# Cross attention on TensorE: the first tile of each group of attention weights transposed by DMA in 16-bit halves

### What does this kernel compute?

```python
# x (8, 100, 128), ctx (8, 1444, 128), all float32; 16 heads of 64; fc_w (1024, 128)
qh = (x @ W_qs).reshape(8, 100, 16, 64)
kh = (ctx @ W_ks).reshape(8, 1444, 16, 64)
vh = (ctx @ W_vs).reshape(8, 1444, 16, 64)
attn = softmax(einsum('bqhd,bkhd->bhqk', qh, kh) / 8.0)
out = einsum('bhqk,bkhd->bqhd', attn, vh).reshape(8, 100, 1024) @ fc_w + fc_b
y = out + x
return (y - mean(y)) * rsqrt(var(y) + 1e-5) * ln_g + ln_b
```

### What does the change do?

The first tile of each group (tiles 0, 3, 6 and 9; in the first batch only 3, 6 and 9) is no longer transposed on TensorE. Its 1536 columns of exponentials are worked on in four parts of 384 columns. GpSimd copies each part so that all low 16-bit halves stand before all high ones (768 16-bit columns), SP issues a DMA transposition of the part into one of three buffers, and GpSimd joins the halves again into float32. VectorE rounds the parts 0 and 1 to wt_hi two steps on; parts 2 and 3 are rounded by ScalarE three steps on (by VectorE in the last group). GpSimd takes the remainders (wt_lo), apart from the one of the stacked last block, which VectorE takes. The splitting of the context on GpSimd is set between these. One product slot moves from tile 12 to tile 9, the loop over the batches 4 to 6 is unrolled in the program, and some buffers share memory. The diff is cut to its core.

```diff
-PRODUCT_SLOTS = [4, 4, 4, 5, 3, 4, 4, 4, 4, 3, 3, 2, 4]
+PRODUCT_SLOTS = [4, 4, 4, 5, 3, 4, 4, 4, 4, 4, 3, 2, 3]
...
+PARTS = 4
+PS = SLOTS // PARTS
+TURNED_BUFS = 3
...
+    def by_dma(kind):
+        return [group.start for group in GROUPS if kind or group.start]
+    def by_pe(kind):
+        return [t for t in range(TILES) if t not in by_dma(kind)]
...
+        turned_halves = [sb(f"turned{i}", [P, 2 * PS, P], U16) for i in range(TURNED_BUFS)]
+        joined = [sb(f"joined{i}", [P, PS, P]) for i in range(PARTS)]
+        halves = [part[:, :, :].rearrange("p s r -> p (s r)").bitcast(U16) for part in joined]
...
+        def high_done(n, p):
+            return (dma_hi_done, n * 2 + p + 1) if p < 2 else (dma_late_hi_done, n * 2 + p - 1)
+        def batches(body):
+            for b in range(B - 1):
+                body(b, min(b, LOOP))
             body(B - 1, LAST)
...
+            def turn_parts(n):
+                for p in range(PARTS):
+                    sp.wait_ge(halved, n * PARTS + (p + 1))
+                    if n * PARTS + p >= TURNED_BUFS:
+                        sp.wait_ge(joined_done, n * PARTS + p + 1 - TURNED_BUFS)
+                    sp.dma_start_transpose(turned_halves[(n * PARTS + p) % TURNED_BUFS][:, :, :], halves[p])\
+                      .then_inc(turned_done[p], 16)
             def body(b, kind):
                 for t in range(TILES):
+                    if t in by_dma(kind):
+                        turn_parts(dma_tile(b, kind, t))
...
+            def halve(b, n, t, p):
+                last_chunk = (P * PS * (p + 1) - 1) // (CS * P)
+                pool.wait_ge(exp_done, b * NC + (CHUNKS * t + last_chunk + 1))
+                if n:
+                    pool.wait_ge(dma_lo_done, (n - 1) * PARTS + p + 1)
+                    if p == PARTS - 1:
+                        pool.wait_ge(dma_rest_done, n)
+                words = weights[:, t % 2, P * PS * p:P * PS * (p + 1)].bitcast(U16)
+                pool.tensor_copy(halves[p].rearrange("p (h k) -> p h k", h=2), words.rearrange("p (k h) -> p h k", h=2))\
+                    .then_inc(halved, 1)
+            def join(n, p):
+                pool.wait_ge(turned_done[p], (n + 1) * 16)
+                words = joined[p][:, :, :].rearrange("p s r -> p (s r)").bitcast(U16)
+                source = turned_halves[(n * PARTS + p) % TURNED_BUFS]
+                pool.tensor_copy(words.rearrange("p (k h) -> p h k", h=2),
+                                 source[:, :, :].rearrange("p (h s) r -> p h (s r)", h=2)).then_inc(joined_done, 1)
+            def low_part(n, g, p):
+                count = min(PS, FULL - PS * p)
+                slots = slice(PS * p, PS * p + count)
+                pool.wait_ge(*high_done(n, p))
+                pool.tensor_tensor(wt_lo[g % 2][:, slots, 0:P], joined[p][:, 0:count, :],
+                                   wt_hi[g % 2][:, slots, 0:P].bitcast(F32), ALU.subtract).then_inc(dma_lo_done, 1)
...
+                for t in by_dma(kind):
+                    n, g = dma_tile(b, kind, t), group_of(t)
+                    halve(b, n, t, 0)
+                    halve(b, n, t, 1)
+                    if g > 1 or (g and not first):
+                        low_part(n - 1, g - 1, 2)
+                        low_part(n - 1, g - 1, 3)
+                    halve(b, n, t, 2)
+                    halve(b, n, t, 3)
+                    if g == 1 and not first:
+                        context_halves(b, 2, first)
+                    join(n, 0)
+                    join(n, 1)
+                    if g == 0:
+                        context_halves(b, 0, first)
+                    join(n, 2)
+                    join(n, 3)
+                    if g == 0:
+                        context_halves(b, 1, first)
+                    low_part(n, g, 0)
+                    low_part(n, g, 1)
+                    if g == NG - 1:
+                        low_part(n, g, 2)
+                        low_part(n, g, 3)
...
+                        if kind or g > 1:
+                            n = dma_tile(b, kind, GROUPS[g - 1].start) if g else dma_tile(b, kind, 0) - 1
+                            if s % PS == 0:
+                                pe.wait_ge(dma_lo_done, n * PARTS + (s // PS + 1))
+                            if s == FULL:
+                                pe.wait_ge(dma_rest_done, n + 1)
...
-                        transpose_weights(t, c)
+                        if t not in by_dma(kind):
+                            transpose_weights(t, c)
...
+                    if t in by_dma(kind) and g and t - 3 in by_dma(kind):
+                        n = dma_tile(b, kind, t - 3)
+                        for p in (2, 3):
+                            act.wait_ge(joined_done, n * PARTS + (p + 1))
+                            act.activation(wt_hi[(g - 1) % 2][:, PS * p:PS * p + PS, 0:P], joined[p][:, :, :], ACT.Copy)\
+                               .then_inc(dma_late_hi_done, 1)
...
+                            if tile - 2 in by_dma(kind) and c == 0:
+                                act.wait_ge(halved, dma_tile(b, kind, tile - 2) * PARTS + PARTS)
...
+                        if t in by_dma(kind):
+                            return
...
+                    def high_part(tile, p):
+                        n, of = dma_tile(b, kind, tile), group_of(tile)
+                        dve.wait_ge(joined_done, n * PARTS + (p + 1))
+                        dve.tensor_scalar(wt_hi[of % 2][:, PS * p:PS * p + PS, 0:P], joined[p][:, :, :], 1.0, None,
+                                          ALU.mult).then_inc(dma_hi_done if p < 2 else dma_late_hi_done, 1)
...
+                    if t - 2 in by_dma(kind):
+                        high_part(t - 2, 0)
+                        high_part(t - 2, 1)
+                    if t == TILES - 1:
+                        high_part(GROUPS[g].start, 2)
+                        high_part(GROUPS[g].start, 3)
...
+                    if t - 3 in by_dma(kind):
+                        n, there = dma_tile(b, kind, t - 3), group_of(t - 3)
+                        dve.wait_ge(*high_done(n, PARTS - 1))
+                        both = wt_hi[there % 2][LOW, FULL, 0:P]
+                        dve.tensor_tensor(both, joined[PARTS - 1][LOW, PS - 1, :], both.bitcast(F32), ALU.subtract)\
+                           .then_inc(dma_rest_done, 1)
```

More of the change, by code:

```diff
@@ L21 @@
 F32R = mybir.dt.float32r
+U16 = mybir.dt.uint16
 ALU = mybir.AluOpType
@@ L105, in cross_attention, with turns, turn, turned @@
     NC = CHUNKS * TILES
+    def by_dma(kind):
+        return [group.start for group in GROUPS if kind or group.start]
+    def by_pe(kind):
+        return [t for t in range(TILES) if t not in by_dma(kind)]
+    def turns(kind):
+        return CHUNKS * len(by_pe(kind))
+    def turn(kind, t, c):
+        return CHUNKS * by_pe(kind).index(t) + c
+    def turned(b, kind, n):
+        return n if kind == 0 else b * turns(1) + (turns(0) - turns(1) + n)
+    def dma_tile(b, kind, t):
+        before = by_dma(kind).index(t)
+        return before if kind == 0 else b * len(by_dma(1)) + (len(by_dma(0)) - len(by_dma(1)) + before)
     QBLOCKS = HEADS // QG
@@ L204, in cross_attention @@
         q_lo = sb("q_lo", [P, TILES * P], F32R)
-        weights = sb("weights", [P, 2, P * FULL + STACK])
+        weights = sb("weights", [P, 2, P * SLOTS])
+        turned_halves = [sb(f"turned{i}", [P, 2 * PS, P], U16) for i in range(TURNED_BUFS)]
+        joined = [sb(f"joined{i}", [P, PS, P]) for i in range(PARTS)]
+        halves = [part[:, :, :].rearrange("p s r -> p (s r)").bitcast(U16) for part in joined]
         wt_hi = [sb(f"wt_hi{i}", [P, SLOTS, group_rows(2 + i)], F32R) for i in range(2)]
@@ L213, in cross_attention @@
         recip_rows = sb("recip_rows", [P, P * len(GROUPS[-1])])
-        attended = sb("attended", [P, ROWS])
+        merged_at = nc.sbuf_base
         A = sb("A", [P, HEADS, P])
+        attended = nc.alloc_sbuf_tensor_at("attended", [P, ROWS], F32, offset=merged_at)
         M = sb("M", [P, HEADS, P])
@@ L237, in cross_attention @@
         squared = sb("squared", [Q, P])
-        z = sb("z", [Q, B, P])
+        z = x_in
         var = sb("var", [Q, B])
@@ L270, in cross_attention @@
         wt_lo_done = sem("wt_lo_done")
+        halved, joined_done = sem("halved"), sem("joined_done")
+        turned_done = [sem(f"turned_done{i}") for i in range(PARTS)]
+        dma_hi_done, dma_late_hi_done = sem("dma_hi_done"), sem("dma_late_hi_done")
+        dma_lo_done, dma_rest_done = sem("dma_lo_done"), sem("dma_rest_done")
         pv_done = sem("pv_done")
@@ L460, in body @@
                         load_queries(b + ahead, n, LOOP if kind in (3, LOOP) else kind + ahead)
-            batches(sp, body)
+            batches(body)
             sp.wait_ge(result_ready, B - 1)
@@ L478, in _ @@
                 pool.memset(part[:, ROWS:TILES * P].bitcast(F32), 0.0).then_inc(filler_set, 1)
+            for i in range(2):
```

(94 more changed lines are left out.)

### What does the profiler show before the change?

The page is one execution under the profiler, slowest core; times in us unless marked ns, Lnnn a source line. Parts: engine busy times, 40 slices in busy tenths (PEclk is TensorE's granted clock), DMA queues, the critical chain, the costliest instruction groups (busy, mean ns, idle before and its releaser), DMA issues.

```text
span 641.5 us, 11718 instructions
## 1 busy us (share of the span) xinstructions
PE 626.4 (98%) x3870; PEld 556.2 (87%) x3870; DVE 486.6 (76%) x1059; ACT 439.2 (68%) x1129; POOL 74.2 (12%) x93
## 2 busy tenths in 40 slices
PE   8989998999999999999999999999999999999997
PEld 7778877899889998898888988889888988889886
DVE  4768877778878788777887688777887687876884
ACT  3767776757777677666777577776776677766771
POOL 5230001400022000210004000130002100040000
PEclk9999999999999999999999999999999999999999
DMA  6021255332424224162310312120120311100001
GB/s 193 23 63 28 63 134 120 92 106 64 89 66 107 75 55 113 43 159 44 68 49 17 88 39 40 42 55 31 38 63 16 86 38 38 41 4 11 14 13 43
DMA packets 53053, 39.66 MB, mean 62 GB/s; under 512 B 36294, under 2 KB 50322, under 8 KB 53010
## 3 DMA queue, kind: packets, MB, share of 16 engines
q1 hardware_dynamic: 52722, 38.12, 24.8%
q10 hardware_dynamic: 288, 0.98, 0.4%
HBM read 27.15 MB, written 11.93 MB: 61 GB/s over the span
## 4 chain that ended last, share of the span: by engine, by line
PE 85%; DVE 8%; ACT 3%; issue 2%; DMA 1%; DVEq 0%; ACTq 0%; SPq 0%
PE tbank L679 17%; PE ring L551 9%; PE pv L748 9%; PE pv L749 9%; PE pv L750 9%; PE ring L552 9%; PE ring L553 9%; PE ring L759 4%; DVE mx L902 3%; DVE wt_lo L1032 2%; PE tbank L681 2%; ACT weights L786 1%; ACT wt_hi L872 1%; PE ring L559 1%; PE ring L592 1%
## 5 line engine op out<-in xcount | busy, mean ns | idle before, releaser
L872 ACT ACTIVATE wt_hi<-tbank 128x512 fp32r<-128x512 f32 (+1 forms) x312 | 181.7, 583 | 172.6 <-PE tbank L679 115.8
L902 DVE TENSOR_REDUCE mx<-ring 128x1 f32<-128x512 f32 (+1 forms) x309 | 193.7, 652 | 89.0 <-PE ring L553 88.6
L1032 DVE TENSOR_TENSOR wt_lo<-tbank,wt_hi 128x512 fp32r<-128x512 f32 (+3 forms) x312 | 189.8, 621 | 34.2 <-ACT wt_hi L872 34.0
L786 ACT ACTIVATE weights<-ring,neg_max 128x512 f32<-128x512 f32 (+1 forms) x309 | 200.7, 660 | 0.4
L679 PEld LDWEIGHTS tbank<-ident,weights 128*128 128x128 f32 (+1 forms) x1144 | 136.1, 140 | 53.8 <-issue 16.9
L679 PE MATMUL tbank<-ident,weights 128*128 128x128 f32 (+1 forms) x1144 | 176.8, 271 | 5.8 <-DVE wt_lo L1032 4.6
L551 PE MATMUL ring<-ctxT_hi,q_hi 128*128 128x512 f32 (+2 forms) x309 | 138.1, 447 | 1.6 <-DVE xT_lo L918 1.6
L748 PE MATMUL pv<-wt_hi,ctx_hi 128*128 128x384 f32 (+1 forms) x341 | 125.9, 369 | 0.0
L552 PE MATMUL ring<-ctxT_lo,q_hi 128*128 128x512 f32 (+2 forms) x309 | 117.9, 382 | 0.0
L553 PE MATMUL ring<-ctxT_hi,q_lo 128*128 128x512 f32 (+2 forms) x309 | 117.5, 380 | 0.0
L749 PE MATMUL pv<-wt_hi,ctx_lo 128*128 128x384 f32 (+1 forms) x341 | 116.9, 343 | 0.0
(11 more groups left out here) (126 smaller groups left out, 465.2 us busy)
## 6 DMA issues: line engine op xcount, KB each, us to landing
q_hi<-q_store_hi SPq DMA_DIRECT2D x28, 200.0 KB, 3.9
q_lo<-q_store_lo SPq DMA_DIRECT2D x28, 200.0 KB, 4.2
ctx_in<-in_ctx_dram SPq DMA_DIRECT2D x7, 704.0 KB
recip_rows<-recip_line SPq DMA_DIRECT2D x24, 192.0 KB, 4.3
q_store_hi<-stage SPq DMA_DIRECT2D x16, 200.0 KB, 2.9
q_store_lo<-stage SPq DMA_DIRECT2D x16, 200.0 KB, 3.8
q_store_hi<-stage SPq DMA_DIRECT2D x16, 150.0 KB, 2.6
q_store_lo<-stage SPq DMA_DIRECT2D x16, 150.0 KB, 3.0
```

The lines of the kernel that those rows point to most:

```text
L786: done = act.activation(weights[:, t % 2, START[c]:START[c] + WIDTH[c]], src[:, 0:WIDTH[c]], ACT.Exp, bias=neg_max[:, t:t + 1], accum_out= ...
L872: act.activation(wt_hi[g % 2][:, CS * c:CS * c + CS, at:at + r], tbank[k % TBANKS][:, :, 0:r], ACT.Copy).then_inc(wt_hi_done, 1)
L902: dve.tensor_reduce(mx[:, t, c:c + 1], src[:, 0:WIDTH[c]], AX.X, ALU.max).then_inc(chunk_max, 1)
L1032: done = dve.tensor_tensor(wt_lo[g % 2][:, part, at:at + r], tbank[k % TBANKS][:, 0:n, 0:r], wt_hi[g % 2][:, part, at:at + r].bitcast(F32) ...
```

### What were the times without the change?

| what | value |
|---|---|
| median of 3 runs | 643.73 us (642.24 to 645.86) |
| the profiled execution: its time, its span | 643.25 us, 641.5 us |
| PE matmul busy | 626.4 us (98%), 3870 matmuls |
| PE weight load busy (overlaps) | 556.2 us (87%) |
| DVE busy | 486.6 us (76%) |
| ACT busy | 439.2 us (68%) |
| POOL busy | 74.2 us (12%), 93 instructions |
| DMA | 39.66 MB, mean 62 GB/s |
| granted TensorE clock | 0.999 |

### What was expected?

TensorE was taken as the bound in every stage; removing 36 to 41 us from it would give 603 to 607 us, and with 5 us lost to engines waiting for each other the forecast was 610 us, range 599 to 635.

### What happened to the run time?

Faster: a run takes 0.59% less time than it did.

The changed kernel takes 639.59 us, the median of 20 runs (636.94 to 644.53), beside 643.66 us before (20 runs): a ratio of 0.9941 with a 95% interval of 0.9921 to 0.9961. It is 4.1 us faster, where 610 us (599 to 635) was predicted. The profiled execution is one of the longer ones, with a span of 642.2 us.

What follows compares the result with a forecast made beforehand.

Steps and rivals of the forecast that it cites:

- What bounds the kernel and what is saved: TensorE, 98% busy, bounds every stage; taking 31 of 104 tiles off it removes 36 to 41 us.
- The term for lost time: In steps without transpositions, scores, maxima and exponentials crowd and engines wait for each other: 5 us of the saving lost.
- What no row priced: DMA transposition: over 18 us for a tile's four parts makes three steps 20 us or more, kernel near 720 us; slower 0.17.
- The added work: GpSimd becomes busy: 16.5 us a tile, 74 us a batch against 71 wanted; at its bound the kernel ends near 630 us.
- VectorE's four smaller copies: VectorE and ScalarE lose PSUM work, gain four smaller copies and one remainder for these tiles; neither becomes the bound.

Runs made afterwards that it cites:

- the same edit: Changed kernel with the reciprocal transfers and query loads issued after the four transpositions, the next context's load standing behind them: 666.77 us, ratio 1.037.

### Why was the prediction wrong?

The forecast was 610 us, from 599 to 635; the kernel took 639.59 us beside 643.66. Faster was right, by 0.6%, but some 33 us of the saving did not come.

**What bounds the kernel and what is saved: right.** The prediction took 31 tiles of 1.17 to 1.32 us off TensorE, 36 to 41 us. With all work for these tiles left out the kernel took 606.48 us, 36.7 us under the 643.21 us measured beside it. So a step without transpositions is not held by its scores, maxima and exponentials, which was the reason that the prediction gave for its lost time.

**The term for lost time was mis-sized: 5 us were taken, 33.1 us were measured.** The step that failed is "I take 5 us for that", the allowance for engines that wait for each other (639.59 - 606.48 is 33.1), together with leaving the transposition's time out of the sum because no row priced it. The main cause of the outcome is that the transposed parts reach VectorE late. With the DMA transpositions alone left out, and all of GpSimd's, VectorE's and ScalarE's added work kept, the kernel took 618.91 us instead of 639.59: 20.7 us. VectorE's wait ahead of its rounding was 39.2 us in the changed kernel and 6.0 us without transpositions. The rounding stands at the head of VectorE's step, in front of the maxima of the next tile and the remainder that frees TensorE's bank, so a late part stops three engines; TensorE's wait for that remainder grew from 4.6 to 22.2 us.

**Why they are late: the queue they share, above all.** All transfers of the steady part go through one queue in SyncE's program order. For one tile of the changed kernel all four parts were ready at 320.8; SyncE was still issuing query loads until 322.5, and the first part, issued behind these loads, landed at 328.1. When the reciprocal transfers and all query loads but the first batch's were put behind the transpositions, and the context load kept in front of them, the whole kernel took 632.95 us, and its batches 2 to 6 took 358.7 us, against 375.7 in the changed kernel and 358.1 with no transposition: in these batches the place in the queue is all that the transpositions cost. Reciprocals and query loads both count. With the reciprocals alone put behind, batches 4 to 6 fell as far (211.7 us from 219.7), but batches 2 and 3 only from 156.0 to 153.5, where with the queries behind too they took 147.3. That kernel took 640.18 us as a whole, since both new orders lose at the start: in the step into batch 1 the first queries come late (12.3 us in place of 6.8 in the first of them), and in batch 1 the reciprocals do. By the medians 14.0 us remain between 632.95 and 618.91, of which the profiles show 9.8, nearly all in that step and in batch 1. Whether another order of the one queue, or other transfers on a second queue, would save them was not tried, so for the start it is not shown that the place in the queue is all of it.

**What no row priced.** The four transpositions of a tile were feared at over 18 us. From the first issue to the last landing they took 6.8 to 10.6 us in the changed kernel, and 6.5 us at the least with query loads and reciprocals held back. By the page's part 3, q1's share of the 16 DMA engines rose from 24.8% of 641.5 us to 47.4% of 642.2 us, so by 145 us for 124 transpositions: 1.17 us of all 16 engines for each 192 KB part (an estimate, as if the rest of the traffic had kept its time). The packets rose by 99,214 while 24.5 MB were added, 247 bytes a packet. The feared size was wrong, but the mechanism named with it, a transposition that lands late, is what held the time.

**The added work: GpSimd was priced too high, the rest too low.** GpSimd was taken to be the busy one with up to 16.5 us a tile. Its copies took 831 ns (separating the halves) and 1058 ns (joining them), and a tile 4 x 0.81 + 4 x 1.02 + 3 x 1.00 + 0.74, about 11.1 us by busy time over counts, so it was 64% busy and not the bound. Yet leaving out all of this work as well as the transpositions brought another 12.4 us (618.91 to 606.48). The prediction said that VectorE's four smaller copies make it no bound; as an average that held (76% busy as before). In batches 4 to 6, the kernel without transpositions against the one with no work at all, the step that ends with tile 12's exponentials, at whose head VectorE rounds two parts, took 5.5 us against 4.8, and the one that ends with tile 7's, in which ScalarE rounds two parts and VectorE takes a remainder, 5.7 against 5.2. But the steps of tiles 3, 6 and 9 have the same roundings by VectorE, those of tiles 4 and 10 the same work as that of tile 7, and they grew by 0.3 us at most. Which of the three engines' work costs these 12.4 us was not separated; that VectorE's remainders take longer beside GpSimd's work (last section) is one untested candidate. The 12.4 us has the clock in it too: at a clock of 0.998 or more the runs were 617.21 and 618.04 us against 604.03 and 604.26.

**The clock.** In the profiled run TensorE stood still for 3.7 us until 332.18, and the granted clock was at half (1.2 GHz) from 330.9 to 337.7; it stood still for 2.4 us until 177.1, and the clock was at half from 177.3 to 180.7. The mean granted clock of the changed kernel's runs was 0.985 to 0.997 against 0.999 in the profile before; at the profiled run's 0.992 that is some 4.5 us (an estimate, 0.007 of 642 us). The prediction had no term for it. With no work for these tiles two of four runs had 0.991 and 0.993 too, so it is not a cost of the transpositions alone.

### What carries over to other kernels?

Work taken off the bounding engine is only as good as the arrival of what replaces it: work out the latest moment at which a consumer in fixed order needs the result, and add up the queue in front of the transfer, not only the transfer. Put a transfer with a deadline ahead of bulk loads that have a whole step of slack, and check what each thing so delayed has to meet itself; here the context load, pushed back by the same edit, cost 25 us in batches 2 to 6 (383.6 us against 358.7 with it kept in front), and the kernel came out 24 us slower than before the change. Spreading transpositions over a second queue is no plain way out: the Trainium skill, "DMA: Bandwidth & Descriptors", section "Silent corruption: two transposing streams in flight at once", says that two streams that transpose at once can corrupt each other and that the later has to wait for the full completion of the earlier. No run here shows it.

### What did the runs show of the hardware that was not expected?

- A DMA transposition of a 128 x 768 part of 16-bit elements within SBUF took 1.21 us of SyncE's queue at the least (median 1.24) and landed 2.5 us after the start of its issue at the least, 3.5 us in the median and 6.5 us at the most. With the reciprocals and queries held back behind the transpositions the median was 2.5 us.
- GpSimd's copy of 768 16-bit columns took 831 ns when it read them apart and wrote them together, and 1058 ns for the opposite.
- VectorE's small subtraction of 36 x 128 took 295 ns in the mean with one operand in PSUM. With both in SBUF it took 289 to 292 ns in the 8 of 31 cases of the changed kernel in which no GpSimd instruction ran beside it, and 656 ns in the mean, up to 1196 ns, in the 23 in which one did. VectorE's rounding of a part, with one SBUF input, took 541 to 558 ns either way. A subtraction alone, and one beside a GpSimd copy:

```profile
98.12 0.29 DVE L1227 TENSOR_TENSOR wt_hi<-joined,wt_hi 36x128 fp32r<-36x128 f32 x1
```

```profile
302.04 0.83 POOL L583 COPY joined<-weights 128x768 uint16<-128x768 uint16 x1
```

```profile
302.12 0.90 DVE L1227 TENSOR_TENSOR wt_hi<-joined,wt_hi 36x128 fp32r<-36x128 f32 x1
```

The Trainium skill, "GPSIMD Engine Reference", section Specifications, names contention between GpSimd and a VectorE instruction with two SBUF inputs. These times agree with it.
